# Four-bit FFN stages: first batch of x quantised tile by tile, gate and up weights awaited apart from down, output stored batch by batch

**Profile.** The page is one execution under the profiler, slowest core; times in us unless marked ns, Lnnn a source line. Parts: engine busy times, 40 slices in busy tenths (PEclk is TensorE's granted clock), DMA queues, the critical chain, the costliest instruction groups (busy, mean ns, idle before and its releaser), DMA issues. The chain is left out here.

```text
span 3176.2 us, 48930 instructions
## 1 busy us (share of the span) xinstructions
PE 2798.0 (88%) x16752; PEld 2342.8 (74%) x16752; DVE 2190.2 (69%) x4063; ACT 1790.8 (56%) x3490; POOL 1566.9 (49%) x1412
## 2 busy tenths in 40 slices
PE   7999987499997999984999677799999999996997
PEld 6898876266655889873888565577777777776886
DVE  6533457388885633348887687688888888886884
ACT  3444444277774444443554333688888888874553
POOL 3211148499994310142232577567766666672321
PEclk9999999699998999996999898899999999998998
DMA  5357428743431146521000466422222222201001
GB/s 181 134 214 290 168 65 193 185 97 90 94 87 63 41 172 236 198 80 69 1 0 1 159 243 261 128 71 71 71 71 71 69 72 68 67 21 55 0 1 53
DMA packets 275570, 334.15 MB, mean 105 GB/s; under 512 B 158871, under 2 KB 203159, under 8 KB 268439
## 3 DMA queue, kind: packets, MB, share of 16 engines
q1 hardware_dynamic: 263830, 236.10, 25.1%
q0 software_dynamic: 11520, 95.24, 8.1%
HBM read 215.51 MB, written 115.74 MB: 104 GB/s over the span
## 5 line engine op out<-in xcount | busy, mean ns | idle before, releaser
L141 PE MATMUL psum<-rounded 128*128 128x512 f32 (+3 forms) x1728 | 629.5, 364 | 116.8 <-DVE x L1637 32.7
L2171 POOL TENSOR_TENSOR plain<-plain 128x512 f32<-128x512 f32 x512 | 516.7, 1041 | 249.0 <-DVE plain L2224 249.0
L142 PE MATMUL psum<-rounded 128*128 128x512 f32 (+3 forms) x1728 | 610.4, 353 | 0.0
L143 PE MATMUL psum<-rounded 128*128 128x512 f32 (+3 forms) x1728 | 609.2, 353 | 0.0
L141 PEld LDWEIGHTS psum<-rounded 128*128 128x128 f32 (+1 forms) x1728 | 340.1, 197 | 161.7 <-issue 85.8
L555 DVE TENSOR_TENSOR rounded<-plain,rounded 128x512 fp32r<-128x512 f32 x272 | 187.8, 691 | 382.7 <-ACT rounded L372 375.2
L2187 ACT ACTIVATE plain<-psum,plain 128x512 f32<-128x512 f32 x512 | 353.8, 691 | 165.9 <-DVE plain L2214 165.5
L2214 DVE TENSOR_REDUCE plain<-psum 128x1 f32<-128x512 f32 x512 | 351.6, 687 | 134.2 <-PE psum L2265 121.8
L143 PEld LDWEIGHTS psum<-rounded 128*128 128x128 f32 (+1 forms) x1728 | 338.8, 196 | 34.8
L1359 POOL TENSOR_TENSOR plain<-plain 128x256 f32<-128x256 f32 (+1 forms) x132 | 157.4, 1210 | 406.1 <-DVE plain L1563 381.2
L142 PEld LDWEIGHTS psum<-rounded 128*128 128x128 f32 (+1 forms) x1728 | 340.1, 197 | 22.7
(11 more groups left out here) (213 smaller groups left out, 5977.9 us busy)
## 6 DMA issues: line engine op xcount, KB each, us to landing
rounded<-qk_d SPq DMA_DIRECT2D x640, 64.0 KB, 2.1
qk_d<-rounded SPq DMA_DIRECT2D x40, 1024.0 KB, 5.3
rounded<-qk_d SPq DMA_DIRECT2D x256, 128.0 KB, 2.6
qk_d<-rounded SPq DMA_DIRECT2D x128, 128.0 KB, 2.9
y_sorted<-plain SPq DMA_DIRECT2D x19, 512.0 KB, 3.7
plain<-x_sorted SPq DMA_DIRECT2D x18, 512.0 KB, 11.1
v_d<-rounded SPq DMA_DIRECT2D x32, 256.0 KB, 3.9
rounded<-v_d SPq DMA_DIRECT2D x64, 128.0 KB, 2.6
```

Of the source, the lines that this page charges most:

```text
L141: nc.tensor.matmul(out_, w_hi, v_hi, start=start, stop=False)
L142: nc.tensor.matmul(out_, w_hi, v_lo, start=False, stop=False)
L143: return nc.tensor.matmul(out_, w_lo, v_hi, start=False, stop=stop)
L2171: nc.gpsimd.tensor_tensor(pr, pr, A.r_sum[:, at:at + 1].to_broadcast([P, SEQ]), ALU.mult).then_inc(S["norm"], 1)
```

**Starting point.**

| what | value |
|---|---|
| median of 3 runs | 3175.6 us (3173.61 to 3175.7) |
| profiled execution, its own time | 3178.08 us |
| its span in the trace | 3176.2 us |
| last stage begins (first SyncE issue) | 2870.26 |
| TensorE's first instruction in it | 2883.85, released by the DMA of the split weights |
| GpSimd dequantises batch 0 in it, four tiles | 2882.75 to 2885.10 |
| TensorE's granted clock, 2883.9 to 2890.3, and 2890.3 to 2896.0 | 0.50, then 0.98 |
| first four-bit stage, 1435.2 to 1476.7 (weights): VectorE busy | 39.89 of 41.50 us |
| last 15 us, 3161.2 to 3176.2 | TensorE 0.00, VectorE 0.06 busy, DMA share 0.84 |

**Computes.**

```python
def fp4_quant_dequant(x):                       # blocks of 16 along the last dimension
    scale = max(max(abs(block)) / 6.0, 1e-12)
    q = _GRID[searchsorted(_MID, abs(x / scale))] * sign(x) * scale    # grid 0, .5, 1, 1.5, 2, 3, 4, 6

def _L1_ffn_ref(x, w_gate, w_up, w_down):       # H = 256, I = 704, fp4_linear quantises both operands
    gate, y = fp4_linear(x, w_gate), fp4_linear(x, w_up)
    return fp4_linear(silu(gate) * y, w_down)

x = emb                                         # (8, 512, 256)
x = x + 0.5 * _L0_ffn_ref(_layernorm(x), ...)
x = x + _L0_attn_ref(_layernorm(x), ...)
x = x + 0.5 * _L0_ffn_ref(_layernorm(x), ...)
x = x + 0.5 * _L1_ffn_ref(_layernorm(x), ...)   # stage ffn_d, touched
x = x + _L1_attn_ref(_layernorm(x), ...)
return x + 0.5 * _L1_ffn_ref(_layernorm(x), ...)   # stage ffn_f, touched, the last stage
```

**Modification.** Batch 0 of x is quantised tile by tile in both four-bit stages: each tile's largest values, scales, reciprocals and scaling are separate instructions, a tile's rounding follows the next tile's scaling, and GpSimd waits for one tile. The semaphores of the later batches count from 1 instead of from 0. A Silu of one column is put at the head of ScalarE's work. In ffn_f the first two weight DMAs (gate and up) have a semaphore of their own; the down weights are awaited at tile 3. The output is stored in ten pieces by the last stage's SyncE queue (seven batches, then 2, 1 and 1 tiles), each as soon as its tiles are final, and only the wait is left behind the last barrier.

```diff
+        OUT_PARTS = [(TT * b, TT * (b + 1)) for b in range(NBATCH - 1)] + [
+            (NTILE - 4, NTILE - 2), (NTILE - 2, NTILE - 1), (NTILE - 1, NTILE)]
...
         def fp4_again_sync(sp, S):
-            for (w, rows, n), dram in zip(WSPLIT, w_split):
-                sp.dma_start(w.rearrange("p a b -> p (a b)").bitcast(F32), dram).then_inc(S["raw"], 16)
+            for i, ((w, rows, n), dram) in enumerate(zip(WSPLIT, w_split)):
+                sp.dma_start(w.rearrange("p a b -> p (a b)").bitcast(F32), dram).then_inc(
+                    S["raw_gate" if i < 2 else "raw"], 16)
+            to = out.rearrange("b (t p) d -> p (b t) d", p=P)
+            for first, last in OUT_PARTS:
+                sp.wait_ge(S["x_new"], last)
+                sp.dma_start(to[:, first:last, :], x[:, first:last, :]).then_inc(common["out"], 16)
...
+            nc.scalar.activation(bias_t[:, 0:1], ident[:, 0:1], ACT.Silu).then_inc(S["table"], 1)
             nc.scalar.activation(F_.neg, ident[:, :], ACT.Copy, scale=-1.0).then_inc(S["neg"], 1)
-            normalise(0)
-            x_abs(0)
+            act.wait_ge(S["ln_shift"], 1)
+            for t in range(TT):
+                nc.scalar.activation(F_.xn[:, t, :], x[:, t, :], ACT.Identity,
+                                     bias=ln_shift[:, t:t + 1], scale=ln_rstd[:, t:t + 1]).then_inc(S["x0n"], 1)
+            for t in range(TT):
+                act.wait_ge(S["x0_unit"], t + 1)
+                nc.scalar.activation(F_.x_abs[:, t, :], F_.xn[:, t, :], ACT.Abs, scale=STEP).then_inc(S["x0_abs"], 1)
...
-                pool.wait_ge(S["xq"], b + 1)
-                if not first:
+                if first:
+                    pool.wait_ge(S["x0q"], t + 1)
+                else:
+                    pool.wait_ge(S["xq"], b)
                     pool.wait_ge(S["xT_ps"], TT * (b - 1) + t + 1)
...
-            for part in (x_amax, x_nscale, x_inv, x_unit, x_more, x_less):
-                part(0)
+
+            def first_x(t):
+                v, per = F_.xn[:, t, :], slice(t * XB // TT, (t + 1) * XB // TT)
+                dve.wait_ge(S["x0n"], t + 1)
+                amax(F_.x_amax[:, per], v, S["x0_amax"])
+                dve.wait_ge(S["x0_amax"], t + 1)
+                nscale(F_.x_nscale[:, per], F_.x_amax[:, per], S["x0_nscale"])
+                dve.wait_ge(S["x0_nscale"], t + 1)
+                nc.vector.reciprocal(F_.x_inv[:, per], F_.x_nscale[:, per]).then_inc(S["x0_inv"], 1)
+                dve.wait_ge(S["x0_inv"], t + 1)
+                unit(v, F_.x_inv[:, per], S["x0_unit"])
+
+            def first_round(t):
+                v, size = F_.xn[:, t, :], F_.x_abs[:, t, :]
+                dve.wait_ge(S["x0_abs"], t + 1)
+                round_(v, size, ALU.add, S["x0_more"])
+                dve.wait_ge(S["x0_more"], t + 1)
+                round_(v, size, ALU.subtract, S["x0q"])
+
+            first_x(0)
+            for t in range(1, TT):
+                first_x(t)
+                first_round(t - 1)
+            first_round(TT - 1)
...
-            else:
-                pe.wait_ge(S["raw"], 16 * len(WSPLIT))
...
             transpose_x(1, 1)
+            if again:
+                pe.wait_ge(S["raw_gate"], 16 * 2)
             for t in range(TT):
+                if again and t == LAG4:
+                    pe.wait_ge(S["raw"], 16 * 4)
                 step(0, t, True, 2)
...
             @block.sync
             def _(sp):
-                sp.dma_start(out.rearrange("b (t p) d -> p (b t) d", p=P), x[:, :, :]).then_inc(common["out"], 16)
-                sp.wait_ge(common["out"], 16)
+                sp.wait_ge(common["out"], 16 * len(OUT_PARTS))
```

More of the change, by code:

```diff
@@ L1324, in macaron @@
             xT_ps = psum[:, 7, 0:KD * P]
-            SEMS = ("store raw wq w_abs wv w_ps w_hi w_lo " + LN_SEMS + " ln_shift neg x_amax x_nscale x_inv x_unit x_abs x_more xq xv"
+            SEMS = ("store raw raw_gate wq w_abs wv w_ps w_hi w_lo " + LN_SEMS + " ln_shift neg table x0n x0_amax x0_nscale x0_inv x0_unit x0_abs x0_more x0q x_amax x_nscale x_inv x_unit x_abs x_more xq xv"
                     " xT_ps xT_hi xT_rest xT_lo g_ps u_ps silu mult h_amax h_nscale h_inv h_unit h_abs h_more hq hv"
@@ L1403, in x_abs @@
             def x_abs(b):
-                act.wait_ge(S["x_unit"], b + 1)
+                act.wait_ge(S["x_unit"], b)
                 nc.scalar.activation(F_.x_abs, F_.xn, ACT.Abs, scale=STEP).then_inc(S["x_abs"], 1)
@@ L1570, in x_amax @@
             def x_amax(b):
-                dve.wait_ge(S["xn"], b + 1)
+                dve.wait_ge(S["xn"], b)
                 amax(F_.x_amax, xn, S["x_amax"])
             def x_nscale(b):
-                dve.wait_ge(S["x_amax"], b + 1)
+                dve.wait_ge(S["x_amax"], b)
                 nscale(F_.x_nscale, F_.x_amax, S["x_nscale"])
             def x_inv(b):
-                dve.wait_ge(S["x_nscale"], b + 1)
+                dve.wait_ge(S["x_nscale"], b)
                 nc.vector.reciprocal(F_.x_inv, F_.x_nscale).then_inc(S["x_inv"], 1)
             def x_unit(b):
-                dve.wait_ge(S["x_inv"], b + 1)
+                dve.wait_ge(S["x_inv"], b)
                 unit(xn, F_.x_inv, S["x_unit"])
             def x_more(b):
-                dve.wait_ge(S["x_abs"], b + 1)
+                dve.wait_ge(S["x_abs"], b)
                 round_(xn, x_size, ALU.add, S["x_more"])
             def x_less(b):
-                dve.wait_ge(S["x_more"], b + 1)
+                dve.wait_ge(S["x_more"], b)
                 round_(xn, x_size, ALU.subtract, S["xq"])
```

**Effect.** The edit hardly moved the run time (-0.43%).

| | before | changed |
|---|---|---|
| median of the runs beside each other | 3174.05 us (3173.29 to 3175.7, 6 runs) | 3161.98 us (3157.21 to 3163.27, 6 runs) |
| ratio changed to before | | 0.9957, 95% interval 0.9947 to 0.9967 |
| profiled execution, span | 3176.2 us | 3160.6 us |
| span, parts outside the two four-bit stages and the end | 2537.1 | 2534.4 |
| the two four-bit stages, to the last addition | 624.1 | 623.7 |

The change is faster: 12.1 us by the medians, 10.5 to 16.8 us by the interval. The last three lines cut the two spans at the first VectorE instruction of each stage. Of the 15.6 us between these two executions, 2.7 lie in parts that the diff does not touch, 12.46 in the end and 0.4 in the two changed stages. A span is printed to 0.1 us, so the times to the end are good to about 0.05 us.

The account below looks back on a forecast made before the run. Each of three places has its own limit; at the end, the uncovered store bounds the kernel. Terms: 11.7 (end) + 0.2 (last stage's head) - 0.8 (first four-bit stage) = 11.1 us off 3175.6, so 3164.5 us, range 3161.7 to 3167.0.

Parts of the forecast that it names:

- the three places: The end, the head of the last stage and the first four-bit stage: 11.7 + 0.2 - 0.8 = 11.1 us off.
- The end: After VectorE's last addition: only the last 128 KB tile is left to store, without the barrier; 11.7 us off.
- The split: At the end: the last store no longer waits for the barrier, and only 128 KB is left to move.
- The earlier pieces cost nothing: Last stage: the output pieces before the last are stored under the pipeline, at no cost in time.
- The feared delay: Last stage's loop: ten stores delay instruction fetches by over 1.2 us each, ending at 3177; slower by over 0.2%: chance 0.02.
- The first four-bit stage loses 0.8 us of VectorE's time: First four-bit stage: VectorE goes straight on to the weights, so its extra 0.8 us is lost.
- The head of the last stage gains 0.2 us: Head of the last stage: tiling and the moved table load net about 0.2 us gained, at most 1.
- the table load gone in front of Silu gives 1.3 back: Head of the last stage, ScalarE: no table load in front of Silu, a gain of 1.3 us.
- The wait that it was set against: Head of the last stage: tile 1's high part, needed by up of tile 0, comes 0.6 us later.

**Why the time fell by 12 us, and which steps of the prediction held.**

The main cause is the store of the output. Before, one DMA of 4 MB stood behind the last stage's barrier, and 14.95 us passed between VectorE's last addition and the end; now 2.49 us pass. With the pieces stored inside the stage and nothing else changed, the kernel took 3159.31 us beside 3175.89 (ratio 0.9951, interval 0.9934 to 0.9968); with the whole change but the one store put back it took 3173.6 beside 3175.89 (ratio 0.9994, interval 0.9984 to 1.0003). The whole change measured 3161.98 beside 3174.05, a ratio of 0.9957 (0.9947 to 0.9967).

The prediction was 3164.5 us from a base of 3175.6, 11.1 us off, in a range of 3161.7 to 3167.0. The direction and the main mechanism held; the gain came out larger, 12.1 us by the medians. The median of 3161.98 us lies 0.3 above the range's lower end, but the kernel before ran at 3174.05 beside it; applied to that, the ratio gives 3160.4 us, below the range. In the one pair of traces the three places add up to 12.9 us (12.46 + 0.58 - 0.15) where the prediction had 11.7 + 0.2 - 0.8 = 11.1, and 2.7 us more lie in parts that the diff does not touch. Point by point:

- **The end: "the term is 11.7 us".** Right in mechanism, too small by 0.8 us; this is the term that was mis-sized most. It was measured as 14.95 - 2.49 = 12.46. The prediction allowed 0.15 us from the last addition to the issue and 2.4 to 2.9 us from issue to landing, on the row of another 128 KB store (2.9); the issue came after 0.03 us, and this store landed in 1.7. Some 0.3 us of that went again, as the span ended about 0.8 us after the landing and not about 0.5 as before. The row of 2.9 is the median of 128 stores in an earlier stage whose queue also carries loads; whether that is why it is longer was not tried. The split was seen rightly: 1.05 us of barrier (only the last tile put behind the barrier: 3.54 us at the end) and 11.4 us that go with the bytes.
- **The earlier pieces cost nothing.** Held within what the traces resolve: the store queue waited 283.9 us of the last stage for x, and the last stage, to its last addition, took 290.4 to 291.7 us in the five traces with pieces and 291.0 and 291.5 in the two without. The feared delay of over 1.2 us at each of ten places would have made it 12 us longer.
- **The first four-bit stage loses 0.8 us of VectorE's time.** The delay was nearly right, but it was not seen as time. The wide passes cost 0.41 to 0.42 us as estimated, and the last rounding of batch 0 ended 0.72 us later (9.76 us behind the layer norm's shift instead of 9.04). VectorE reached the weights 13.03 us into the stage instead of 12.51, so 0.52 of it arrived there. The whole stage was 0.15 us longer in the changed trace, less than traces of the same work differ (with x in whole batches it took 331.4, 333.2 and 333.6 us).
- **The head of the last stage gains 0.2 us.** The step that failed in mechanism is "the table load gone in front of Silu gives 1.3 back". The load did leave that place, but before the change it lay in time in which ScalarE had nothing to do: behind it Silu still waited 0.43 us for gate. The first product (VectorE's first multiplication of Silu and up) then waited for up, which ends after Silu in either kernel (2892.5 against 2891.1 before, 2888.8 against 2887.1 after). So this credit does not exist. The wait that it was set against, 0.6 us for the part of tile 1 that up of tile 0 needs, did not limit the kernel before either: that part was there at 2888.64, and gate ran until 2890.3. The two sizes would also have given 0.7, not 0.2. What gains is that up of tile 0 starts at 18.96 us into the stage instead of 20.05, since gate is over before tile 1 arrives.
- **TensorE's clock was left out of the sum.** It decides what that start is worth. Up took 2.1 us at the full clock (granted 1.00, 2.4 GHz); in the kernel with the whole change but its single store put back nearly all of it ran at the half clock (0.50, 1.2 GHz), and the first product came at 22.64 us into the stage, later than the 22.32 of before and the 21.15 of the change. Even in the changed trace a lead of 1.17 us shrinks to 0.38 by the fourth product, because gate of that tile got the full clock back later: between 40 and 41 us into the stage the granted clock was 0.65 before and is 0.50 now. At the very end the order is the other way round, and the last tile's down runs at 1.00 where it had run at 0.53. Summed to the last addition the last stage gained 0.58 us in that pair of traces; three other traces in which batch 0 is quantised tile by tile are 0.26 us faster, 0.58 slower and 0.64 slower than before there. The heads are worth nothing that these runs resolve, and no run here held the clock fixed to measure them apart from it. The separate wait for gate and up weights and the Silu at the head of ScalarE's work were not run one by one; the two together, added to the store in pieces, moved the start of up from 19.79 to 19.63 us.

The rows behind the head, first of the kernel before (the copy of tile 1's part, the table load, Silu, gate's last matmul, the step that reads the copy, the first product):

```profile
2888.28 0.36 ACT L1413 ACTIVATE rounded<-psum 128x256 fp32r<-128x256 f32 x1
2888.66 1.28 ACT L1444 ACT_TABLE_LOAD   x1
2889.84 0.49 PE L143 MATMUL psum<-rounded 128*128 128x352 f32 x1
2890.14 0.41 PE L1735 MATMUL psum<-rounded 128*128 128x256 f32 x1
2890.38 0.76 ACT L1444 ACTIVATE plain<-psum 128x704 f32<-128x704 f32 x1 [0.43 <-PE psum L143]
...
2892.62 0.89 DVE L1647 TENSOR_TENSOR plain<-plain,psum 128x704 f32<-128x704 f32 x1 [6.36 <-PE psum L143]
```

Then of the changed kernel:

```profile
2875.99 0.66 PE L1758 MATMUL psum<-ident,plain 128*128 128x128 f32 x2 [10.00 <-POOL plain L1361]
...
2878.97 0.42 ACT L1472 ACTIVATE plain<-plain 128x256 f32<-128x256 f32 x1 [1.85 <-DVE plain L1574]
2879.29 0.36 ACT L1420 ACTIVATE rounded<-psum 128x256 fp32r<-128x256 f32 x1
2879.71 0.58 PE L1770 MATMUL psum<-rounded 128*128 128x256 f32 x1 [3.06 <-ACT rounded L1420]
...
2888.89 0.89 DVE L1684 TENSOR_TENSOR plain<-plain,psum 128x704 f32<-128x704 f32 x1 [4.85 <-PE psum L143]
```

They also show where the lead of quantising tile by tile goes. TensorE transposes tile 0 at 8.25 us into the stage instead of 13.55, 5.3 us earlier. But ScalarE copies the result only behind the absolute values of all four tiles, so TensorE stands idle for 3.06 us, and gate begins 2.7 us earlier. Up then waits 1.44 us for tile 1, whose copy stands behind the normalising of batch 1, and 1.1 us of the lead are left. A kernel with another order on ScalarE was not run.

Two windows of each trace show this clock, in the fourth tile's gate and in the last tile's down (us, busy us and count of PE, PEld, DVE, ACT and POOL, PEclk, DMA share, GB/s). The kernel before:

```profile
2910.30:2911.30 1.00, 1.00 (x6) 1.00 (x5) 1.00 (x2) 0.00 (x0) 0.00 (x0) 0.65 0.00 0
...
3158.30:3160.30 2.00, 2.00 (x12) 2.00 (x12) 0.00 (x0) 0.00 (x0) 0.00 (x0) 0.53 0.00 0
```

The changed kernel:

```profile
2907.74:2908.74 1.00, 1.00 (x5) 1.00 (x4) 1.00 (x4) 0.00 (x0) 0.59 (x1) 0.50 0.00 0
...
3155.74:3157.74 2.00, 1.91 (x17) 1.71 (x15) 0.05 (x1) 0.00 (x0) 0.00 (x0) 1.00 0.00 0
```

- **Range.** The terms were uncertain by about 1 us, but the runs of one kernel differ by more: the parts that no kernel here touched took 2530.7 to 2537.1 us in the seven traces. A range built from the changed parts alone was narrow for that.

The rate behind the end can be checked with the profile. From 1.7 us for 128 KB to 13.5 us for 4096 KB a store moved 344 GB/s over a fixed 1.3 us, and 512 KB landed in 2.9 us where this gives 2.8. The Trainium skill, page "DMA: Bandwidth & Descriptors", section "Specifications", puts a core's share of HBM at about 358 GB/s, and the traces agree within 4%. The Trainium skill, page "DMA: Bandwidth & Descriptors", section "Anatomy of one DMA — SWDGE (gpsimd) path", fits a fixed 2.0 us plus the bytes at 436 GB/s for a DMA issued from GpSimd; by that a 128 KB store would take about 2.3 us (an estimate from the page's figures), and these stores, issued from SyncE, took 1.7. The measurement decides.

**What to carry to other kernels.**

When a kernel ends in one store of a tensor that was final piece by piece, read the time from the last compute instruction to the end of the span: the bytes divided by the store's rate, plus the barrier, is about what issuing the pieces inside the stage takes away, and only the last piece's landing stays. Size that last piece small, but expect little of it (with 128 KB in place of 512 KB the end was 0.85 us shorter here). For a gain of under a microsecond at the head of a stage, look whether the next consumer waits for something else, such as an instruction queued on another engine behind work for later tiles, and whether TensorE is at the half clock there; either can swallow it. Before a table load or another long instruction is counted as a gain, look at what the instruction behind it waited for.

**What the runs showed of the hardware.**

- TensorE's rise to the full clock came at different points of the same instruction stream in different executions: in the head of the last stage the granted clock was 1.00 from 17.4 us on in the changed kernel, while TensorE stood idle, and still 0.50 until 22.0 in the one with the whole change and its single store put back, with equal work and equal idle times before. That moved the first product by 1.5 us.
- A narrow VectorE instruction was held up beside GpSimd: the scale of 16 columns took 0.17 us with GpSimd idle and 0.37 us where GpSimd was multiplying a tile, and the wide passes kept 0.41 to 0.42. In the first four-bit stage of the changed kernel the same operation over 44 columns took 2.97 us beside a GpSimd multiplication of 3.67 us and ended within 0.1 us of it; without GpSimd it took 0.18.
- The load of ScalarE's table took 1.28 us, and the Silu behind it started 0.02 us later; at the stage's head it lay in time that was idle before.
